# A small first tile, and another order of the opening loads, in a recurrent kernel

## The diff under test

The columns of x of group 0, a 32x32 identity repeated on each block of 32 partitions, and the initial state are laid out by the host as one tensor, `first`, of 104 columns. Its transfer is issued first, then the biases, w_ih, the three parts of w_hh, and whole xT and ident behind them. Group 0's gate products, the preset by rows and the initial state read `first`; group 1's gate products and the cast of ident wait for xT and ident. The matmuls of ones are 72 columns wide instead of 64.

```diff
 
         gi = sb("gi", [P, GROUPS, 4 * GATE])
         units = sb("units", [P, (T + 1) * SLOT + 3 * GATE])
-        h_init = sb("h_init", [P, UNITS])
+        first = sb("first", [P, Q * 32 + 32 + UNITS])
         n_tanh = sb("n_tanh", [P, GATE])
         zT = sb("zT", [P, GATE])
         r_tanh = sb("r_tanh", [P, GATE])
@@ -202,9 +202,9 @@
         GI_BANKS, BIAS_BANK = (6, 3, 5, 5), 4
 
 
-        LOADS_X = ((xT, "xT"), (w_ih, "w_ih"))
-        LOADS_G = ((ident, "ident"), (biases, "biases"))
-        LOADS_H = ((h_init, "h_init"),)
+        LOADS_X = ((first, "first"), (w_ih, "w_ih"))
+        LOADS_G = ((biases, "biases"),)
+        LOADS_H = ((xT, "xT"), (ident, "ident"))
         LOADS_S = ((w_deltaT, "w_deltaT"), (w_dt, "w_dt"), (w_step[:, :, D:], "w_bc"), (cols, "cols"), (step_bias, "step_bias"), (a_log, "a_log"))
         SPREAD_B = ((b1_all, "b1"), (ln_g_all, "ln_g"), (ln_b_all, "ln_b"), (b2_all, "b2"))
         ALL_X, ALL_G, ALL_H, ALL_S = (16 * len(x) for x in (LOADS_X, LOADS_G, LOADS_H, LOADS_S))
@@ -468,11 +468,12 @@
                     sp.wait_ge(read_ready[k - 2], nth(k - 2, Q, 1))
                 sp.dma_start(bc_all[:, k % 3, n:2 * n], bc_rows[:, k, n:2 * n].unsqueeze(1).broadcast_to([COPIES, P // COPIES, n])).then_inc(c_spread[k], 16)
 
-            load(LOADS_X, loaded_x)
+            load(LOADS_X[0:1], loaded_x)
             load(LOADS_G, loaded_g)
-            load(LOADS_H, loaded_h)
+            load(LOADS_X[1:], loaded_x)
             for gate in (0, 2, 1):
                 sp.dma_start(w_hh[:, gate], t_in["w_hh"][:, gate]).then_inc(loaded_hh[gate], 16)
+            load(LOADS_H, loaded_h)
             load(LOADS_S, loaded_s)
 
             w1_steps, emb_steps, qkv_steps = (2, 4, 5, 6, 8, 9, 10, 12), (14, 16, 17, 18), (20, 21, 22, 24, 25, 26)
@@ -518,16 +519,24 @@
                                    start=True, stop=True, skip_group_check=True)
                 mm.then_inc(bias_psum, 1)
 
+            def tokens_of_group(g, q):
+
+                if g == 0:
+                    return first[:, q * 32:(q + 1) * 32]
+                return xT[:, q, g * GROUP:(g + 1) * GROUP].rearrange("p t b -> p (t b)")
+
             def input_gates(g):
 
                 if g == 0:
                     pe.wait_ge(loaded_x, ALL_X)
+                elif g == 1:
+                    pe.wait_ge(loaded_h, ALL_H)
                 if g == GROUPS - 1:
                     pe.wait_ge(gi_ready, GROUPS - 1)
                 for q in range(Q):
                     for j in range(4):
                         mm = pe.matmul(banks[32 * j:32 * j + 32, GI_BANKS[g], GATE:4 * GATE],
-                                       xT[:, q, g * GROUP:(g + 1) * GROUP].rearrange("p t b -> p (t b)"), w_ih[:, q, j, :],
+                                       tokens_of_group(g, q), w_ih[:, q, j, :],
                                        start=(q == 0), stop=(q == Q - 1), skip_group_check=True)
                 mm.then_inc(gi_psum, 1)
 
@@ -535,7 +544,7 @@
 
                 for j in range(4):
                     rows, t0 = slice(32 * j, 32 * j + 32), 32 * j + s % GROUP * BL
-                    mm = pe.matmul(banks[32 * j:32 * j + BL, bank, 0:c1 - c0], ident[rows, t0:t0 + BL], gi[rows, s // GROUP, c0:c1],
+                    mm = pe.matmul(banks[32 * j:32 * j + BL, bank, 0:c1 - c0], first[rows, Q * 32 + t0 - 32 * j:Q * 32 + t0 - 32 * j + BL], gi[rows, s // GROUP, c0:c1],
                                    start=True, stop=False, skip_group_check=True)
                 return mm
 
@@ -660,7 +669,7 @@
                 pe.matmul(banks[:, bank, 0:P], idle_b[:, 0:P], idle_b[:, 0:P], start=True, stop=True)
 
             pe.wait_ge(idle_ready, 1)
-            unread(STEP_BANK, 108, GATE)
+            unread(STEP_BANK, 108, 72)
             gate_biases()
             input_gates(0)
             preset_r(0)
@@ -1104,9 +1113,9 @@
             dve.tensor_copy(gi[:, :, 0:GATE], b_gates[:, 0:GATE].unsqueeze(1).broadcast_to([P, GROUPS, GATE])).then_inc(bias_ready, 1)
             take_gi(0)
             dve.wait_ge(gate_zero, 5)
-            dve.wait_ge(loaded_h, ALL_H)
+            dve.wait_ge(loaded_x, ALL_X)
             dve.tensor_copy(slot(0).rearrange("p (c k) -> p c k", k=3)[:, :, 0:3:2],
-                            h_init[:].unsqueeze(2).broadcast_to([P, UNITS, 2])).then_inc(h0_set, 1)
+                            first[:, Q * 32 + 32:].unsqueeze(2).broadcast_to([P, UNITS, 2])).then_inc(h0_set, 1)
             dve.wait_ge(h0_set, 1)
             for s in range(T):
                 if s - 1 in INPUT_GATES:
@@ -1377,8 +1386,7 @@
                 pool.wait_ge(winv_ready, w + 1)
                 pool.tensor_scalar(w_raw[:, w, at], w_raw[:, w, at], w_inv[:, w:w + 1], MAGIC, ALU.mult, ALU.add).then_inc(wround_done, 1)
 
-            pool.wait_ge(loaded_x, ALL_X)
-            pool.wait_ge(loaded_g, ALL_G)
+            pool.wait_ge(loaded_h, ALL_H)
             pool.tensor_copy(ident_b[:], ident[:, 0:P]).then_inc(small_ready, 1)
             pool.wait_ge(loaded_s, ALL_S)
             small()
@@ -1504,9 +1512,11 @@
     for c in range(CORES):
         mine = slice(c * BL, (c + 1) * BL)
         h0 = g["cond_2048"][mine]
+        xT = g["x"][mine].transpose(2, 1, 0).reshape(Q, P, T, BL).transpose(1, 0, 2, 3)
         own = {
-            "xT": g["x"][mine].transpose(2, 1, 0).reshape(Q, P, T, BL).transpose(1, 0, 2, 3),
-            "h_init": h0.T.reshape(Q, P, BL).transpose(1, 2, 0).reshape(P, UNITS),
+            "xT": xT,
+            "first": np.concatenate([xT[:, :, 0:GROUP].reshape(P, Q * 32), np.tile(np.eye(32, dtype=np.float32), (P // 32, 1)),
+                                     h0.T.reshape(Q, P, BL).transpose(1, 2, 0).reshape(P, UNITS)], axis=1),
         }
         maps.append(shared | {k: np.ascontiguousarray(v) for k, v in own.items()})
     return maps
```

## What the kernel has to compute

```python
def cell(h, x):
    gi = x @ W_ih + b_ih
    gh = h @ W_hh + b_hh
    i_r, i_z, i_n = jnp.split(gi, 3, axis=-1)
    h_r, h_z, h_n = jnp.split(gh, 3, axis=-1)
    r = jax.nn.sigmoid(i_r + h_r)
    z = jax.nn.sigmoid(i_z + h_z)
    n = jnp.tanh(i_n + r * h_n)
    h_new = (1.0 - z) * n + z * h
    return (h_new, h_new)
xs = jnp.swapaxes(inputs, 0, 1)
_, hs = jax.lax.scan(cell, initial_state, xs)
...
x = x + scan_layer(hs)
x = x + ffn(attention(x, cond))
```

## The kernel as it stood

| what | value |
| --- | --- |
| time, median of 3 runs | 132.49 us (131.54 to 133.24) |
| the profiled execution's own time | 131.59 us |
| its span, core 5 (the slowest) | 129.4 us |
| spans of cores 0 to 7 | 126.6, 129.2, 126.4, 127.7, 129.0, 129.4, 126.9, 128.5 us |
| mean granted clock of TensorE, cores 0 to 7 | 0.987, 0.921, 0.946, 0.969, 0.959, 0.957, 0.984, 0.960 |
| granted clock on core 5: 0 to 8, 8 to 10, 10 to 14, 14 to 16, 16 to 25 us | 1.00, 0.75, 0.50, 0.54, 1.00 |
| granted clock on core 0, 0 to 20 us | 1.00 |
| busy on core 5: PE, DVE, ACT, POOL | 82%, 69%, 52%, 49% |
| filler matmuls of PE, core 5: 108 of 64 columns | 1.09 to 6.43 us, then one of 128 columns to 6.60 us |
| bias products start, and idle time of PE before them, core 5 | 8.89 us, 2.29 us, ended by the landing of the biases |
| the same on core 0 | 7.09 us, 1.21 us, ended by the landing of the biases |

### Its profile

How to read it: one execution, slowest core, us unless ns; L and a number is a source line. 1 busy time by engine, 2 the same in 40 slices (tenths; PEclk the granted TensorE clock), 3 DMA queues, 4 the chain that set the end, 5 groups by cost and what they waited for, 6 DMA issues and landing times.

```text
span 129.4 us, 6450 instructions; the slowest of 8 cores (126.4 to 129.4 us)
## 1 busy us (share of the span) xinstructions
PE 105.8 (82%) x2665; PEld 70.6 (55%) x2665; DVE 89.8 (69%) x290; ACT 67.4 (52%) x271; POOL 63.4 (49%) x124
## 2 busy tenths in 40 slices
PE   6928999898989889898889897829876979659671
PEld 6903566665766666666666565616344845413130
DVE  1003455657688788888988897989985097679981
ACT  3000236466574765665636768666714566139740
POOL 7000300004567759489699899699882007311120
PEclk9985599999999999999999999995999999999998
DMA  6794001114132252231322321106585700000001
GB/s 67 183 307 117 5 0 46 48 29 126 46 110 63 52 135 53 53 119 46 108 66 48 109 60 41 51 22 181 140 242 165 243 35 5 0 8 0 0 0 41
DMA packets 10338, 10.25 MB, mean 79 GB/s; under 512 B 2754, under 2 KB 9410, under 8 KB 10308
## 3 DMA queue, kind: packets, MB, share of 16 engines
q1 hardware_dynamic: 10308, 9.83, 27.5%
HBM read 9.63 MB, written 0.19 MB: 76 GB/s over the span
## 4 chain that ended last, share of the span: by engine, by line
DVE 38%; PE 23%; issue 10%; POOL 10%; ACT 9%; DMA 5%; DVEq 1%; SPq 1%; POOLq 0%
PE banks L580 7%; DMA biases<-in_biases 5%; DVE state L1069 5%; DVE units L1012 4%; DVE n_pre L1005 4%; DVE rn L1002 4%; ACT n_tanh L821 3%; PE banks L529 3%; PE banks L538 3%; DVE soft L1055 3%; DVE x2T L1087 2%; POOL fed L415 2%; POOL read L432 2%; POOL rate L399 2%; PE banks L654 2%
## 5 line engine op out<-in xcount | busy, mean ns | idle before, releaser
L580 PE MATMUL banks<-w_hh,units 128*4 128x64 f32 x1536 | 28.0, 222 | 6.5 <-DVE units L1019 5.8
L580 PEld LDWEIGHTS banks<-w_hh,units 128*4 128x4 f32 x1536 | 22.0, 88 | 13.8 <-DVE units L1019 12.7
L813 ACT ACTIVATE r_tanh<-banks 128x64 f32<-128x64 f32 x32 | 7.2, 224 | 29.1 <-PE banks L580 28.9
L545 PE MATMUL banks<-gi,ident 128*128 128x64 f32 (+1 forms) x108 | 19.1, 295 | 0.2 <-ACT r_tanh L813 0.2
L654 PE MATMUL banks<-w1i,ident_b 128*128 128x512 bf16 x62 | 16.2, 392 | 3.4 <-DVE h_pre L1258 1.2
L399 POOL TENSOR_TENSOR rate<-soft,a_pos 128x512 f32<-128x512 f32 (+1 forms) x7 | 9.0, 1279 | 19.2 <-DVE soft L1055 19.2
L432 POOL TENSOR_TENSOR read<-state,bc_all 128x256 f32<-128x256 f32 (+1 forms) x16 | 13.1, 823 | 8.7 <-DVE state L1069 8.7
L545 PEld LDWEIGHTS banks<-gi,ident 128*128 128x128 f32 x108 | 14.7, 189 | 4.2 <-issue 0.4
L415 POOL TENSOR_TENSOR fed<-du,bc_all 128x256 f32<-128x256 f32 (+1 forms) x16 | 12.8, 825 | 0.2 <-POOL du L408 0.2
L1012 DVE STREAM_TRANSPOSE units<-n_tanh 128x64 f32<-128x64 f32 x32 | 9.5, 296 | 4.6 <-ACT n_tanh L821 1.3
L1002 DVE SCALAR_TENSOR_TENSOR rn<-r_tanh,banks 128x64 f32<-128x64 f32 x32 | 6.9, 216 | 8.0 <-ACT r_tanh L813 5.5
(11 more groups left out here) (171 smaller groups left out, 188.6 us busy)
## 6 DMA issues: line engine op xcount, KB each, us to landing
w_raw<-in_w SPq DMA_DIRECT2D x16, 128.0 KB, 3.6
bc_all<-bc_rows SPq DMA_DIRECT2D x12, 128.0 KB
w_ih<-in_w_ih SPq DMA_DIRECT2D x1, 768.0 KB, 7.3
w_hh<-in_w_hh SPq DMA_DIRECT2D x3, 256.0 KB, 6.7
w_qkv<-in_w_qkv SPq DMA_DIRECT2D x6, 128.0 KB, 3.6
w_emb<-in_w_emb SPq DMA_DIRECT2D x4, 128.0 KB, 3.5
b_all<-in_b SPq DMA_DIRECT2D x1, 512.0 KB, 5.3
ln_g_all<-in_ln_g SPq DMA_DIRECT2D x1, 512.0 KB, 6.2
```

Of the source, the lines that this page charges most:

```text
L545: return pe.matmul(banks[:, bank, 0:c1 - c0], ident[:, t0:t0 + P], gi[:, s // GROUP, c0:c1], start=True, stop=False, skip_group_check=True)
L580: mm = pe.matmul(banks[32 * j:32 * j + BL, bank, 0:GATE], h_of(s, q), w_hh[:, gate, q, j], start=False, stop=(q == Q - 1), skip_group_chec ...
```

## Forecast, written ahead of the run

The prediction took TensorE's wait for the first loads on the slowest core as the bound where the change acts. Step 1 earlier by 3.1 us, less 0.4 us for w_hh, gave 2.7 us and 129.8 us, range 128.2 to 131.6.

## Timing with the edit

Run time went down by 0.58%.

| | before | changed |
| --- | --- | --- |
| time, median of 20 runs each | 132.13 us (131.17 to 133.46) | 131.38 us (130.19 to 132.57) |
| ratio to before, 95% interval | | 0.9942 (0.9914 to 0.9970) |
| spans of cores 0 to 7 in the profiled execution | 126.6, 129.2, 126.4, 127.7, 129.0, 129.4, 126.9, 128.5 us | 126.8, 128.4, 126.7, 127.7, 129.7, 126.7, 128.8, 128.3 us |
| mean of these spans | 127.96 us | 127.89 us |

The kernel became faster by 0.6%, about 0.75 us, where 2.0% had been forecast. Executions in which the cores of one die ran slow are left out of the ratios, and the profile of the run with xT and ident before w_hh was such a one, so it is missing from the table further down.

The account below looks back on a forecast made before the run.

Parts of the forecast that it names:

- its first step: Before step 0: w_ih at 7.8 us instead of 8.5, first hidden products at 9.7 us instead of 12.79.
- its second: From step 0 to step 1: step 1 near 13.3 us instead of 16.35, 3.1 us earlier.
- an early start reaches the end: Step 1 to the end: cores 5 and 0 differ by 2.8 us in span, so nearly all of a late start carries.
- 0.4 us off for w_hh: Deducted from the 3.1 us, as w_hh lands 6.7 us after its issue and may become the last wait.
- strongest counter-case: Step 0: late xT and ident, or w_hh, hold TensorE, the clock drops there, and the time ends at 133.5 us.
- The clock stays at full: TensorE at the start: wider filler shortens the idle gap to under 1 us, so the clock does not drop.
- The wider filler: Opening matmuls of 72 for 64 columns: 5.34 us becoming about 6.0.
- cores like core 0: Cores that start early in the kernel before: gain only about 1 us, but aren't the slowest.

## Afterwards

### Why the prediction was right in its first step and wrong in its second

The main cause of the small gain: step 0 started 1.84 us sooner on the mean of the cores, but step 1 could start only 0.48 us sooner and step 2 only 0.21 us. Between step 0 and 1 stand the 16 gate products of group 1, and two things that they need came only near 12 us: x of that group, which the change had moved behind the 768 KB of w_hh, and the next block of TensorE's instructions. With TensorE idle meanwhile, its clock fell there instead of ahead of step 0. The number that shows it is the mean time from step 0 to step 1: 3.21 us before, 4.57 us changed, 2.29 us in a run where nothing held TensorE between them. The measured gain, 0.75 us, is more than the two profiled executions leave at step 2; that rest is not explained here beyond the scatter from one execution to another.

- **The earlier start of the gate products was right.** Said: w_ih in at 7.8 us, step 0's hidden products at 9.7 us instead of 12.79. Measured: the gate products started at 7.2 to 8.1 us on the eight cores and those hidden products at 9.1 to 10.0 us. The bias products ran before w_ih had landed and off the path, as said, but for core 0, whose filling was the longest: there they began at 7.49 us, right behind it, and held the gate products until 8.06 us, when w_ih had been in since about 7.3.
- **That an early start reaches the end was right in the profiles.** Said: from core 0 and core 5 before, nearly all of it. From step 2 to the end the kernel before takes 110.5 us on the mean and the changed one 110.7 us, and the eight cores of the kernel before, which start step 2 anywhere from 15.9 to 19.1 us, all need 110.0 to 111.2 us. The times bear it out less well: with xT on a semaphore of its own and with x of two groups in the first tile step 2 came 0.7 and 1.05 us earlier than with the change in the profiles, yet their ratios, 0.991 and 0.993, are not told apart from the change's 0.994.
- **The step that failed: to take the stretch from step 0 to step 1 from core 0 of the kernel before.** Said: step 1 near 13.3 us, with 0.4 us off for w_hh. On core 0 before, xT had landed long ago. In the changed kernel the wait before group 1's gate products was up to 1.8 us, and step 1's hidden products started at 13.0 to 14.7 us, 14.0 on the mean and 14.66 on the slowest core. The prediction named this as its strongest counter-case, then gave it no term in the sum. The 0.4 us for w_hh was of the right size: its third part cost 0.4 to 1.3 us on five cores and less on the others, 0.44 on the mean.
- **"The clock stays at full" failed.** It held through the gate products and the hidden products of step 0. Five cores of eight then fell to the lower level between 11 and 13 us, as many as had fallen before the change. On core 4 group 1's and group 2's gate products took 1.58 and 1.51 us instead of 0.86. A run with matmuls of ones in the gap kept the clock at 1.00 on all cores and took 2.31 us from step 1 to 2 instead of 2.59, so from there on the clock is worth 0.3 us of the mean.
- **The wider filler was mis-sized, and early cores did not gain.** Said: 5.34 us becoming 6.0, and about 1 us for cores like core 0. The 108 matmuls took 4.5 to 5.9 us (mean 5.24) with 64 columns and 4.9 to 6.3 us (mean 5.60) with 72; their length goes by the moment at which the core's clock rises (last section). On core 0 it grew from 4.63 to 6.31 us, step 0's hidden products came at 9.95 us instead of 9.54, and the span was 126.8 us instead of 126.6.

What the runs say of the two waits. With xT and ident put before w_hh the wait moved to w_hh, 1.65 us on core 0, and the kernel took 0.992 of before, as the change does (0.994). With xT on a semaphore of its own step 1 came 0.5 us earlier than with the change, and six cores waited for xT itself, so ident was not the whole of it. With x of two groups in the first tile no core waited for data there, step 1 came 0.84 us earlier, and all eight stopped for 0.29 to 1.05 us in the middle of these products with nothing to wait for. The two waits lie one over the other, so taking away the first uncovered the second. In the changed kernel itself they end almost together: it came to the place of the stop 1.5 to 1.9 us after the transfer of the next instructions had ended, and where TensorE did stop it went on 1.2 to 1.6 us after that end.

That the second is a wait for instructions is shown by where it falls: after 218 or 219 recorded matmuls with 50, 108 and 142 fillers in front, and the next one 127 later. It was there before the change too, on the cores that were early (0.75 us on core 0, until 11.92 us), and unseen on the late ones, as they got to it when the block was in. The profile's page lists 21 instruction transfers of one queue with 0.34 MB in all, 16 KB each. The Trainium skill (Runtime: NRT & Kernel Launch, section "Instruction fetch mechanics") tells of blocks of 16 KiB, or 256 instructions, that are fetched while the one before runs; 127 matmuls with a weight load each are 254, close to a block, and the trace agrees. It calls the cost of a block's edge "mostly hidden"; here it was up to 2.3 us, and the measurement decides.

When the block moves can be read from the packets of its queue in the traces, and it is its start that is late. In the kernels with 108 matmuls of ones in front the block's transfer began 2.8 to 4.7 us after TensorE had entered the block before (the 92nd recorded matmul, 127 ahead of the stop). With 50 in front TensorE came to that place only at 10.2 to 11.8 us, as the opening loads were running out, and the transfer began 0.6 to 1.7 us after it. The next block, with the loads in, began 1.1 us after TensorE had gone on, on all eight cores of the run with x of two groups in the first tile. The transfer itself took 0.9 to 2.1 us in all of these. So the start is late while the opening loads run, 2161 KB by their sizes, with a mean busy share of the DMA engines of 0.92 or more from 6 to 10 us on every core of the changed kernel. That the loads hold it back is the likely reading, and no run with fewer bytes tests it. The Trainium skill (DMA: Bandwidth & Descriptors, section "Queues, rings and completion order") says that a DMA engine takes turns between its queues, packet by packet; no run here shows that, and by itself it doesn't explain a start that waits for microseconds.

It stays open what the kernel would gain with both waits gone: both tries, 50 and 142 matmuls of ones in front, moved the edges of the blocks, and lost more later than they won.

### What to carry to other kernels

A load moved to the back of the queue is paid for by its first reader. After taking something off the start, walk on to the next operation that needs a late load, and give its landing a term in the sum, by bytes: here all of it had to land before step 1, in whatever order. Take a core that runs early in the old kernel as a measure only as far as it has the same loads landed, and look at it for idle time with no releaser, as that shows what stands behind the wait you remove. Filler matmuls are not free: they use up instruction blocks and shift every later edge.

### What the hardware did that was not expected

- **The place of the instruction blocks costs whole microseconds.** The four kernels with another number of opening fillers and the one with 28 more took 65.7 to 66.4 us from step 2 to step 31, where those with 108 of them and none in the gap took 64.7 to 65.0, for the same work. The profile shows part of it: with 28 matmuls more in the gap, TensorE's stops of the kind issue between 20 and 85 us add up to 1.2 us on the mean of the cores, and to 0.4 us in the kernel before. The rest was not followed.
- **The granted clock reads 1.00 while the opening matmuls run at the lower level.** In core 6 of the run with fillers of 256 columns (stretches of core 6, columns as above) PE has 11 of them in 2 us, then 18, then 20; the clock column shows 1.00 throughout:

```profile
2.00:4.00 2.00, 2.00 (x11) 1.42 (x10) 0.00 (x0) 0.00 (x1) 0.80 (x8) 1.00 1.10 62
4.00:6.00 2.00, 2.00 (x18) 1.67 (x16) 0.00 (x0) 0.00 (x0) 0.00 (x0) 1.00 0.65 209
6.00:8.00 2.00, 2.00 (x20) 1.78 (x19) 0.00 (x0) 0.00 (x0) 0.00 (x0) 1.00 0.97 266
```

  By the starts of the single matmuls there is one every 213 ns until 4.6 us, which is 1.2 columns a nanosecond, and one every 109 ns after it, 2.35 a nanosecond. The core's first record of the clock is at 4.55 us, so the 1.00 ahead of it stands for no record, and the matmuls show the lower level. In the changed kernel the 72-column matmuls come every 60 ns and then every 33 ns, and the switch falls at 3.9 to 6.9 us from core to core. In the kernel before it falls at 3.8 to 6.8 us, so the 1.00 that the table there gives from 0 us on is wrong for that stretch too.
- **The landing time of a transfer that shares its semaphore can be read too early.** xT read 6.0 to 6.8 us on the eight cores with a shared semaphore, and 6.4 to 9.0 us with one of its own (6.8 and 9.0 on core 5).
